# Cross-attention kernel: the last chunk of the probabilities is transposed first, with its 66 columns alone

## The chip, the cores and the metric

One core of one Trainium2 chip. The metric is the device time of one execution in microseconds (us), median of several runs. The kernel is written engine by engine, with semaphores set by hand: TensorE (PE) multiplies and transposes, ScalarE (ACT) and VectorE (DVE) work beside it and empty PSUM, SyncE (SP) issues the transfers.

## What is computed

One layer of a perceiver block on x (16 batches of 64 rows, 512 wide) and a context of 1601 keys a batch: cross-attention, self-attention, and a feed-forward part with ternary weights. Nearly all of the time is cross-attention, and the change lies in it:

```
q = layernorm(x) @ w_q.T + b_q ; k = ctx @ w_k.T + b_k ; v = ctx @ w_v.T + b_v     # 16 heads of 32
scores = where(mask == 0, -1e9, einsum('bhqd,bhkd->bhqk', q, k) / sqrt(32))
attn   = softmax(scores, axis=-1)                                                 # 64 x 1601 a head
x      = x + (einsum('bhqk,bhkd->bhqd', attn, v)) @ w_o.T + b_o
```

## The kernel before

The context of a batch is projected to keys kT and values v_sb with three products each of high and low halves (`split_products`, L374 to L383, called by `pe_fill`, L385). Such a piece of 12 matmuls, with 512, 322 or 256 columns in each, is called a fill; ACT or DVE empties each one from PSUM.

A batch is worked on in two phases s = 0 and 1, each for half of the heads; there are 32 phases. In each of them `pe_phase` (L412) takes four pieces of scores (L439, keys in four stretches of 402), and later four turns, `turn(0)` to `turn(3)` (L443 to L459). Between these stand fills for the other phase, so that PE has work while DVE caps and adds the mask (L670), ACT raises to exponentials (L599) and DVE divides by the sum (L678). The order is written out by hand on each engine; the semaphores alone tie the engines together.

A turn transposes the probabilities prob[i], 128 partitions (two heads of 64 rows) by 1608 keys, into probT[i], where the keys stand in partitions. That takes 13 chunks of 128 keys by two heads, so 26 transposes. In each, the chunk of prob (64 rows by 128 keys) is loaded as weights, and the identity of 64 columns is streamed against it. The two heads lie in different halves of the rows. Chunks 0 to 7 (part 0) go to PSUM banks 0 and 1, chunks 8 to 12 (part 1) to banks 2 and 3. After the last chunk of a part and head, `turned` is raised, and `lay` (L582) copies the part to probT: ACT for head 0, DVE for head 1, first part 0, then part 1. The last chunk, LAST = 12, has only 65 true keys (1536 to 1600, padded to 66); before, it too is transposed with 128 columns, the rest of which nothing uses: `weigh` (L461) takes 65 partitions of it.

What a turn waits for: its prob[i] (`prob_ready`); for i = 0 that all scores of the phase have been taken out of PSUM; for the others, that both engines have laid the turn before (`laid`). In a phase with s = 0 the fills between turns have 512 columns, 12 matmuls; with s = 1 the one between `turn(0)` and `turn(1)` has 256 columns. Last of all, in batch 15 with s = 1, output products (`fill2`, L931) stand where fills stood.

The lines that matter here:

```
PARTS = (range(0, 8), range(8, CH))
turn(0); fill(6); turn(1); fill(7); turn(2); fill(8); turn(3); fill(9)      # L506 to L513
eng.wait_ge(turned, per_batch(b, 32, 16 * s + 4 * i + 2 * part + h + 1))    # lay, ahead of each copy
```

Of the kernel before, what the change touches and what calls it, by code (L numbers as in the profile page):

```python
# [33 lines left out]
P = 128  # L34
B, S, D = 16, 64, 512
# [13 lines left out]
S2P = S2 + S2 % 2  # L49
# [3 lines left out]
HG = G // 2  # L53
# [11 lines left out]
LAST = CH - 1  # L65
# [31 lines left out]
PARTS = (range(0, 8), range(8, CH))  # L97
# [17 lines left out]
def chunk_rows(c):  # L115
    return min(P, S2 - P * c)
# [17 lines left out]
def build(nc, x, ctx, mask, xw_q, xb_q, xw_k, xb_k, xw_v, xb_v, xw_o, xb_o,  # L134
          aw_q, ab_q, aw_k, ab_k, aw_v, ab_v, aw_o, ab_o, rot_c, rot_s,
          w_gate, w_up, w_down, out):
    with ExitStack() as whole:
        def sem(name):
            return whole.enter_context(nc.semaphore(name))

        PS = whole.enter_context(nc.psum_tensor("PS", [P, 8, BANK], F32))
# [22 lines left out]
        ident = fixed.put("ident", [P, P])  # L164
# [41 lines left out]
        prob = [Area(turns_at + held * (i + 1)).put(f"prob{i}", [P, CH * P]) for i in range(4)]  # L206
# [112 lines left out]
        turned = sem("turned")  # L319
# [28 lines left out]
        def emptied_count(b, s, n):  # L348
            if s < 0:
                return emptied_at(b - 1, order_of(1, n))  # L350
            return emptied_at(b, order_of(s, n))
# [14 lines left out]
        def shares(b):  # L366

            return b % 2 == 1

        def per_batch(b, n, value):  # L370
            return b * n + value
# [13 lines left out]
        def pe_fill(pe, b, s, n, first=False, part_ready=None):  # L385

            kind, j, i = FILLS[s][n]
            if s == 1 and (kind, i) == ("k", 0) and not part_ready:
                ready = 2 * TILE_ORDER.index(j) + 2
                pe.wait_ge(hi_ready, per_batch(b, 2 * TILES, 2 * TILES + ready))  # L390
                pe.wait_ge(lo_ready, per_batch(b, 2 * TILES, 2 * TILES + ready))
            if not first or any(ALL_BANKS[order_of(s, m)] == ALL_BANKS[order_of(s, n)] for m in range(n)):
                pe.wait_ge(*bank_emptied(b, s, n))
            bank = bank_of(s, n)
            if kind == "k":
                g = HG * (1 - s) + i
                gs = slice(g * P, (g + 1) * P)
                mm = split_products(pe, PS[:, bank, 0:TILE_COLS[j]], [
                    (wk_hi[:, k, gs], wk_lo[:, k, gs], c_hi[j][:, k, :], c_lo[j][:, k, :]) for k in range(KC)], part_ready)
            elif i == LAST:  # L400
                pe.wait_ge(pair_hi_ready, shared_fills_saved(b) + 1)
                pe.wait_ge(pair_lo_ready, shared_fills_saved(b) + 1)
                mm = split_products(pe, PS[:, bank, :], [
                    (pair_hi[:, k, :], pair_lo[:, k, :], wv_hi[:, k, :], wv_lo[:, k, :]) for k in range(KC)])
            else:
                m = chunk_rows(i)
                cs = slice((i - TILE_C0[j]) * P, (i - TILE_C0[j]) * P + m)
                mm = split_products(pe, PS[0:m, bank, :], [
                    (c_hi[j][:, k, cs], c_lo[j][:, k, cs], wv_hi[:, k, :], wv_lo[:, k, :]) for k in range(KC)])
            mm.then_inc(filled, 1)  # L410

        def pe_phase(pe, b, s, fills, rows=None):  # L412

            def fill(n):
                if fills:
                    pe_fill(pe, b, s, n)

            def keys_emptied(j):

                for m in range(NF[1 - s]):  # L420
                    if FILLS[1 - s][m][0:2] == ("k", j):
                        pe.wait_ge(*emptied_count(b, s - 1, m))

            def scores(n):

                if n == 0:
                    pe.wait_ge(q_ready, per_batch(b, 2, s + 1))
                    pe.wait_ge(o_taken, per_batch(b, 2 * HG, HG * s + 1))
                    keys_emptied(0)
                else:  # L430
                    pe.wait_ge(capped, per_batch(b, 8 * SB, 4 * SB * s + 4 * n + 1))
                    if n in (1, 2):
                        keys_emptied(n)
                    else:
                        keys_emptied(3)
                for i in range(4):
                    for h in range(HG):
                        rows = slice(DK * i, DK * i + DK)
                        mm = pe.matmul(PS[S * h:S * h + S, i, 0:SW], q_now[rows, s, h, :],  # L439
                                       kT[rows, HG * s + h, n * SW:(n + 1) * SW], start=True, stop=True)  # L440
                mm.then_inc(qk_done, 1)

            def turn(i):  # L443

                pe.wait_ge(prob_ready, per_batch(b, 8, 4 * s + i + 1))
                if i == 0:
                    pe.wait_ge(capped, per_batch(b, 8 * SB, 4 * SB * (s + 1) + 1))
                else:
                    for e in ("act", "dve"):
                        pe.wait_ge(laid[e], per_batch(b, 16, 8 * s + 2 * i))  # L450
                for part in range(2):
                    for c in PARTS[part]:
                        for h in range(HG):
                            rows = slice(S * h, S * h + S)
                            at = (c - PARTS[part][0]) * S
                            mm = pe.transpose(PS[:, 2 * part + h, at:at + S], prob[i][rows, c * P:(c + 1) * P],  # L456
                                              ident[rows, rows])
                            if c == PARTS[part][-1]:
                                mm.then_inc(turned, 1)  # L459

            def weigh(h):  # L461

                if h == 0:
                    for e in ("act", "dve"):
                        pe.wait_ge(laid[e], per_batch(b, 16, 8 * (s + 1)))
                    if s == 0:
                        for phase, chunks in ((-1, EARLY_V[-3:]), (0, LATE_V[-2:])):
                            for m in range(NF[phase]):
                                if FILLS[phase][m][0] == "v" and FILLS[phase][m][2] in chunks:
                                    if FILLS[phase][m][2] < LAST or shares(b - 1):  # L470
                                        pe.wait_ge(*emptied_count(b, phase, m))
                        if not shares(b - 1):
                            pe.wait_ge(pair_moved, 16 * ((b + 1) // 2))
                        pe.wait_ge(end_there, 16 * (b + 1))
                g = HG * s + h
                for c in range(CH):
                    m = chunk_rows(c)
                    for i in range(4):
                        mm = pe.matmul(PS[DK * i:DK * i + DK, OB, S * h:S * h + S],  # L479
                                       v_sb[0:m, c, P * g + DK * i:P * g + DK * i + DK],  # L480
                                       probT[i][0:m, h, c, :], start=(c == 0), stop=(c == CH - 1))
                mm.then_inc(pv_done, 1)

            if rows:
                for n in range(SB):
                    scores(n)
                    rows(n)
                turn(0)
                rows(4, 0)
                turn(1)  # L490
                rows(4, 1)
                turn(2)
                rows(5, 0)
                turn(3)
                rows(5, 1)
                weigh(0)
                rows(6, 0)
                weigh(1)
                rows(6, 1)
                return  # L500
            for n in range(SB):
                scores(n)
                fill(n)
            fill(4)
            fill(5)
            turn(0)  # L506
            fill(6)
            turn(1)
            fill(7)
            turn(2)  # L510
            fill(8)
            turn(3)
            fill(9)  # L513
            if s == 0:
                fill(10)
                fill(11)
            weigh(0)
            fill(12 - 2 * s)
            weigh(1)
            for n in range(13 - 2 * s, NF[s]):  # L520
                if (s, n) != (1, SHARED_FILL) or shares(b):
                    fill(n)
# [1310 lines left out]
```

## Time and profile before

| | |
|---|---|
| median of 3 runs | 1856.29 us (1855.22 to 1857.21) |
| the profiled execution, its own time | 1857.42 us |
| its span, first to last instruction | 1855.3 us |
| PE busy in the span | 1823.4 us, 98% |
| PE weight loads, DVE, ACT busy | 1341.3, 1022.1, 750.7 us |
| granted clock of TensorE, mean | 1.000 |

In the profile, PE is TensorE's matmuls and PEld its weight loads, which run beside them. The own time of the profiled execution is 2.1 us over its span, and 1.1 us over the median of the runs. A matmul's time in the trace reaches from its start to when its result has left the array, so consecutive ones overlap: the pace is the distance between starts, not the duration.

### The profile page before, as it was taken

What the parts mean: (1) busy time and instruction counts of PE and PEld (TensorE: products, weight loads), DVE (VectorE), ACT (ScalarE), POOL (GpSimd) and SP (SyncE); (2) the same over time, 40 slices, a digit from 0 to 9 for tenths busy, and PEclk for the clock granted to TensorE, in tenths of its full rate; (3) what the DMA queues carried; (4) which work ended last, traced back from release to release, by engine and by line L of the source; (5) the groups of instructions that cost most, each with busy time, mean ns of one, the idle gap of its engine ahead of it and who ended that gap; (6) DMA issues with size and microseconds to landing.
All of it is one profiled execution on the core that took longest, in us unless ns stands there. A gap on an engine that the chain in (4) does not pass through costs nothing.

```text
span 1855.3 us, 46166 instructions
## 1 busy us (share of the span) xinstructions
PE 1823.4 (98%) x20564; PEld 1341.3 (72%) x20564; DVE 1022.1 (55%) x2447; ACT 750.7 (40%) x1147; POOL 53.6 (3%) x45
## 2 busy tenths in 40 slices
PE   7999999999999999999999999999999999999998
PEld 6777777777777777777777777777777776565544
DVE  5454545454555555555546464646454544665886
ACT  4243434343434343434334343434342432435465
POOL 0000000000000000000000000000000001161000
PEclk9999999999999999999999999999999999999999
DMA  7020201010101010101011011101110104434000
GB/s 208 1 72 10 73 2 58 24 58 16 58 22 57 19 46 27 55 28 47 27 47 36 24 50 33 50 24 50 33 50 25 50 4 154 154 115 122 2 17 29
DMA packets 76661, 91.74 MB, mean 49 GB/s; under 512 B 36657, under 2 KB 53041, under 8 KB 74801
## 3 DMA queue, kind: packets, MB, share of 16 engines
q1 hardware_dynamic: 76464, 88.80, 15.4%
q8 instruction: 162, 2.65, 0.6%
q14 instruction: 35, 0.28, 0.0%
HBM read 83.52 MB, written 4.19 MB: 47 GB/s over the span
## 4 chain that ended last, share of the span: by engine, by line
PE 95%; DVE 2%; issue 1%; ACT 1%; DMA 0%; SPq 0%; DVEq 0%
PE PS L380 24%; PE PS L381 21%; PE PS L382 20%; PE PS L456 7%; PE PS L931 6%; PE PS L439 6%; PE PS L479 6%; PE PS L962 3%; PE PS L1005 1%; PE PS L1024 0%; PE PS L1055 0%; DMA c_raw<-in_ctx 0%; PE PS L1036 0%; PE PS L997 0%; DVE prob L670 0%
## 5 line engine op out<-in xcount | busy, mean ns | idle before, releaser
L380 PE MATMUL PS<-c_hi,wk_hi 128*128 128x512 f32 (+2 forms) x1024 | 375.8, 367 | 9.6 <-DVE c_lo L1677 9.6
L381 PE MATMUL PS<-c_lo,wk_hi 128*128 128x512 f32 (+2 forms) x1024 | 355.9, 348 | 0.0
L382 PE MATMUL PS<-c_hi,wk_lo 128*128 128x512 f32 (+2 forms) x1024 | 352.6, 344 | 0.1
L541 ACT ACTIVATE kT<-PS,bk_col 128x512 f32<-128x512 f32 (+2 forms) x176 | 111.3, 633 | 534.8 <-PE PS L382 534.8
L380 PE MATMUL PS<-wv_hi,c_hi 128*128 128x512 f32 x768 | 314.5, 410 | 0.6 <-DVE kT L543 0.6
L670 DVE CUSTOM_DVE_ANT_0 prob<-PS,nmask,nmax 128x402 f32<-128x402 f32 x384 | 221.2, 632 | 155.8 <-issue 155.8
L381 PE MATMUL PS<-wv_lo,c_hi 128*128 128x512 f32 x768 | 304.8, 397 | 0.0
L382 PE MATMUL PS<-wv_hi,c_lo 128*128 128x512 f32 x768 | 301.2, 392 | 0.0
L380 PEld LDWEIGHTS PS<-c_hi,wk_hi 128*128 128x128 f32 x1024 | 193.0, 188 | 114.1 <-issue 53.8
L599 ACT ACTIVATE prob<-prob,nmax 128x1608 f32<-128x1608 f32 x128 | 208.4, 1632 | 18.1 <-DVE nmax L670 18.1
L382 PEld LDWEIGHTS PS<-c_hi,wk_lo 128*128 128x128 f32 x1024 | 193.5, 189 | 23.1
L381 PEld LDWEIGHTS PS<-c_lo,wk_hi 128*128 128x128 f32 x1024 | 193.9, 189 | 18.2 <-issue 0.2
L526 ACT ACTIVATE v_sb<-PS 128x512 f32<-128x512 f32 (+1 forms) x120 | 68.3, 597 | 279.8 <-PE PS L382 165.6
L380 PEld LDWEIGHTS PS<-wv_hi,c_hi 128*128 128x128 f32 x768 | 144.1, 188 | 38.6 <-DVE kT L543 0.9
L382 PEld LDWEIGHTS PS<-wv_hi,c_lo 128*128 128x128 f32 x768 | 144.2, 188 | 34.4
L381 PEld LDWEIGHTS PS<-wv_lo,c_hi 128*128 128x128 f32 x768 | 144.3, 188 | 27.5
L568 DVE TENSOR_TENSOR c_lo<-c_raw,c_hi 128x1024 fp32r<-128x1024 f32 (+2 forms) x126 | 118.6, 983 | 74.4 <-ACT c_hi L565 74.4
L526 ACT ACTIVATE probT<-PS 128x512 f32<-128x512 f32 (+1 forms) x256 | 118.1, 514 | 92.4 <-PE PS L456 91.1
L527 DVE COPY v_sb<-PS 128x512 f32<-128x512 f32 x80 | 55.2, 690 | 180.2 <-PE PS L382 180.1
L456 PEld LDWEIGHTS PS<-ident,prob 64*128 64x128 f32 x3328 | 114.3, 139 | 47.5 <-issue 39.9
L527 DVE COPY probT<-PS 128x512 f32<-128x512 f32 (+1 forms) x256 | 138.8, 584 | 15.1 <-PE PS L456 12.2
L678 DVE TENSOR_SCALAR prob<-prob,rinv 128x1608 f32<-128x1608 f32 x128 | 137.1, 1071 | 4.5
(195 smaller groups left out, 1826.4 us busy)
## 6 DMA issues: line engine op xcount, KB each, us to landing
c_raw<-in_ctx SPq DMA_DIRECT2D x31, 1024.0 KB, 5.3
c_raw<-in_ctx SPq DMA_DIRECT2D x16, 644.0 KB, 4.8
c_raw<-in_ctx SPq DMA_DIRECT2D x18, 512.0 KB, 4.2
raw<-in_w_gate SPq DMA_DIRECT2D x2, 2048.0 KB, 10.2
raw<-in_w_up SPq DMA_DIRECT2D x2, 2048.0 KB, 8.2
raw<-in_w_down SPq DMA_DIRECT2D x2, 2048.0 KB, 8.4
pair_raw<-in_ctx SPq DMA_DIRECT2D x16, 128.0 KB, 3.2
x_n<-in_x SPq DMA_DIRECT2D x1, 2048.0 KB, 12.4
```

The costliest lines, as they stand in the source:

```text
L380: pe.matmul(psum, lh, rh, start=(i == 0), stop=False)
L381: pe.matmul(psum, lh, rl, start=False, stop=False)
L382: last = pe.matmul(psum, ll, rh, start=False, stop=(i == n - 1))
L439: mm = pe.matmul(PS[S * h:S * h + S, i, 0:SW], q_now[rows, s, h, :], kT[rows, HG * s + h, n * SW:(n + 1) * SW], start=True, stop=True)
L456: mm = pe.transpose(PS[:, 2 * part + h, at:at + S], prob[i][rows, c * P:(c + 1) * P], ident[rows, rows])
L479: mm = pe.matmul(PS[DK * i:DK * i + DK, OB, S * h:S * h + S], v_sb[0:m, c, P * g + DK * i:P * g + DK * i + DK], probT[i][0:m, h, c, :], st ...
L526: return eng.activation(dst, src, ACT.Copy)
L527: return eng.tensor_copy(dst, src)
L568: eng.tensor_tensor(c_lo[j][:, ks, :], c_raw[j][:, ks, :], hi.bitcast(F32), ALU.subtract).then_inc(lo_ready, 1)
L599: act.activation(prob[i][:, 0:S2W], prob[i][:, 0:S2W], ACT.Exp, scale=-1.0, bias=nmax[:, i, SB - 1:SB], accum_out=rsum[:, i:i + 1]).then_i ...
L670: dve.tensor_tensor_reduce(prob[i][:, keys_of], PS[:, i, 0:SW], nmask[:, keys_of], 1.0, nmax[:, i, n - 1:n] if n else BIG, ALU.add, ALU.mi ...
L678: dve.tensor_scalar(prob[i][:, 0:S2W], prob[i][:, 0:S2W], rinv[:, i:i + 1], None, ALU.mult).then_inc(prob_ready, 1)
```

## The change

In a turn, the chunks are taken in the order 12, 0, 1, ... 11 in place of 0 to 12. A chunk's columns end at S2P = 1602, so chunk 12 is loaded as 66 columns and writes 66 partitions. Part 0 is reported after chunk 7 as before, part 1 after chunk 11 in place of chunk 12. Banks and places in them stay, and so do all other instructions.

```
-                for part in range(2):
-                    for c in PARTS[part]:
-                        for h in range(HG):
-                            rows = slice(S * h, S * h + S)
-                            at = (c - PARTS[part][0]) * S
-                            mm = pe.transpose(PS[:, 2 * part + h, at:at + S], prob[i][rows, c * P:(c + 1) * P],
-                                              ident[rows, rows])
-                            if c == PARTS[part][-1]:
-                                mm.then_inc(turned, 1)
+                for c in [LAST, *range(LAST)]:
+                    part = 0 if c in PARTS[0] else 1
+                    for h in range(HG):
+                        rows = slice(S * h, S * h + S)
+                        at = (c - PARTS[part][0]) * S
+                        keys = slice(c * P, min((c + 1) * P, S2P))
+                        mm = pe.transpose(PS[0:keys.stop - keys.start, 2 * part + h, at:at + S], prob[i][rows, keys],
+                                          ident[rows, rows])
+                        if c in (PARTS[0][-1], LAST - 1):
+                            mm.then_inc(turned, 1)
```

PE's order at the first turn of the loop (batch 0, s = 0), before. A row is line, operation, out<-in and the output's size, "x" the count in a row:

```order
L380 MATMUL PS<-wv_hi,c_hi_56 128x512
L381 MATMUL PS<-wv_lo,c_hi_56 128x512
L382 MATMUL PS<-wv_hi,c_lo_64 128x512
L456 MATMUL PS<-ident,prob_88 128x64 x26
L380 MATMUL PS<-wv_hi,c_hi_56 128x512
```

And the same place with the change:

```order
L380 MATMUL PS<-wv_hi,c_hi_56 128x512
L381 MATMUL PS<-wv_lo,c_hi_56 128x512
L382 MATMUL PS<-wv_hi,c_lo_64 128x512
L457 MATMUL PS<-ident,prob_88 66x64 x2
L457 MATMUL PS<-ident,prob_88 128x64 x24
L380 MATMUL PS<-wv_hi,c_hi_56 128x512
```

The two transposes of chunk 12 have moved from the end of the 26 to their head, and their output has 66 partitions. It is so in all 128 turns.

## Rows read from the trace of the kernel before

**Rows 1.** The page, busy time of each engine: us (share of the span) xinstructions.
```profile
PE 1823.4 (98%) x20564; PEld 1341.3 (72%) x20564; DVE 1022.1 (55%) x2447; ACT 750.7 (40%) x1147; POOL 53.6 (3%) x45
```

**Rows 2.** The page, the chain that ended last: shares by engine and by line.
```profile
PE 95%; DVE 2%; issue 1%; ACT 1%; DMA 0%; SPq 0%; DVEq 0%
PE PS L380 24%; PE PS L381 21%; PE PS L382 20%; PE PS L456 7%; PE PS L931 6%; PE PS L439 6%; PE PS L479 6%; PE PS L962 3%; PE PS L1005 1%; PE PS L1024 0%; PE PS L1055 0%; DMA c_raw<-in_ctx 0%; PE PS L1036 0%; PE PS L997 0%; DVE prob L670 0%
```

**Rows 3.** L456 alone, both its forms: durations in ns min/median/max.
```profile
L456 PEld LDWEIGHTS PS<-ident,prob x3328: 134/140/143, 105.8 to 1588.7; 64*128 64x128 f32 x196
L456 PE MATMUL PS<-ident,prob x3328: 221/222/273, 105.8 to 1588.8; 64*128 64x64 f32 x196
```

**Rows 4.** Timeline of PE around a turn with s = 0: start us, us, operation.
```profile
300.74 0.40 PE L381 MATMUL PS<-wv_lo,c_hi 128*128 128x512 f32 x1
300.97 0.39 PE L382 MATMUL PS<-wv_hi,c_lo 128*128 128x512 f32 x1
301.29 1.03 PE L456 MATMUL PS<-ident,prob 64*128 64x64 f32 x26
302.25 0.50 PE L380 MATMUL PS<-wv_hi,c_hi 128*128 128x512 f32 x1
...
305.23 1.03 PE L456 MATMUL PS<-ident,prob 64*128 64x64 f32 x26
```

**Rows 5.** Timeline of that turn's first 2, 4 and 8 transposes, in narrow windows.
```profile
301.29 0.28 PE L456 MATMUL PS<-ident,prob 64*128 64x64 f32 x2
...
301.29 0.34 PE L456 MATMUL PS<-ident,prob 64*128 64x64 f32 x4
...
301.29 0.47 PE L456 MATMUL PS<-ident,prob 64*128 64x64 f32 x8
```

**Rows 6.** Other forms with idle or changed array ahead of some: durations min/median/max.
```profile
L479 PE MATMUL PS<-probT,v_sb x6656: 216/219/244, 125.4 to 1595.8; 128*32 128x64 f32 x180, 65*32 65x64 f32 x16
...
L1024 PE MATMUL PS<-k,q x512: 217/217/265, 1677.1 to 1731.2; 32*64 32x64 f32 x171
...
L931 PE MATMUL PS<-aw_xo,featT x64: 592/592/697, 1560.3 to 1600.8; 128*128 128x512 f32 x64
...
L1036 PE MATMUL PS<-ident,p x64: 272/273/329, 1680.5 to 1735.9; 128*128 128x128 f32 x64
```

**Rows 7.** Weight loads of those forms: durations min/median/max.
```profile
L479 PEld LDWEIGHTS PS<-probT,v_sb x6656: 106/110/113, 125.4 to 1595.8; 128*32 128x32 f32 x180, 65*32 65x32 f32 x16
...
L1024 PEld LDWEIGHTS PS<-k,q x512: 127/133/133, 1677.1 to 1731.1; 32*64 32x64 f32 x171
...
L1771 PEld LDWEIGHTS PS<-ident,any_rep x2: 183/184/186, 83.4 to 83.5; 64*128 64x128 f32 x2
```

**Rows 8.** Timeline of all engines around turn(1) with s = 1, batch 2.
```profile
343.08 1.63 ACT L599 ACTIVATE prob<-prob,nmax 128x1608 f32<-128x1608 f32 x1
...
344.03 1.08 DVE L527 COPY probT<-PS 128x512 f32<-128x512 f32 x2
...
344.70 0.91 ACT L526 ACTIVATE probT<-PS 128x512 f32<-128x512 f32 x2
...
345.35 0.28 PE L382 MATMUL PS<-c_hi,wk_lo 128*128 128x256 f32 x1
```

**Rows 9.** Timeline, three more turns ahead of which PE waits: first and last phase.
```profile
110.80 1.02 PE L456 MATMUL PS<-ident,prob 64*128 64x64 f32 x26 [0.99 <-DVE probT L527]
...
1578.59 1.02 PE L456 MATMUL PS<-ident,prob 64*128 64x64 f32 x26 [1.08 <-DVE prob L678]
...
1582.25 1.02 PE L456 MATMUL PS<-ident,prob 64*128 64x64 f32 x26 [0.73 <-DVE probT L527]
```

**Rows 10.** Timeline, the copies behind the turn of rows 4.
```profile
302.04 0.60 ACT L526 ACTIVATE probT<-PS 128x512 f32<-128x512 f32 x1
302.07 0.69 DVE L527 COPY probT<-PS 128x512 f32<-128x512 f32 x1
```

**Rows 11.** Timeline of PE at that turn(1): a narrow window.
```profile
345.71 0.30 PE L456 MATMUL PS<-ident,prob 64*128 64x64 f32 x3
```

## The prediction

> **What bounds the kernel now.** I read the page first. PE is busy for 98% of the span, the other engines for 55% at most [rows 1], and the chain that ended last is PE for 95% of it, with the transposes of L456 as 7% [rows 2]. So a nanosecond taken from PE's path counts, unless PE waits for another engine soon after. Next I read L456 by itself: 3328 transposes, which is 128 turns of 26, of 222 ns each, and some of up to 273 ns [rows 3]. Where the long ones stand is the point of this case.
>
> The timeline of one turn shows its build. A turn of 26 reaches over 1.03 us [rows 4]. In narrow windows its first two end 0.28 us after its start, the first four after 0.34, the first eight after 0.47 [rows 5]. So transposes come in pairs, one for each head, a pair each 0.0625 us, and 0.28 + 12 x 0.0625 gives the 1.03 us. A lone transpose takes 0.222 us, yet the first pair ends only after 0.27 to 0.28: in each turn the first pair is some 50 ns longer than all others (273 against 222 [rows 3]). The reader is to see in this the first weight load: from the second pair on, the next weights are loaded while the pair before streams, but nothing covers the first load. The fill ahead doesn't cover it either: the last matmul of the fill starts at 300.97, fills pace at 0.23 us, and the turn starts at 301.29, so 0.09 us after the fill has streamed [rows 4]; PE uses its array as 128*128 there and as 64*128 in the turn, and the loads of the new form start only then.
>
> **Does what is exposed go with the columns?** Other forms show the same step between median and maximum [rows 6]: 32 columns of weights 219 to 244, so 25 ns (L479); 64 columns 217 to 265, so 48 ns (L1024); 128 columns 592 to 697, so 105 ns (L931). That is 0.75 to 0.82 ns a column, through zero. Transposes of 128 columns show half of it, 51 ns here [rows 3] and 56 ns at L1036 [rows 6], so 0.40 to 0.44 ns a column. Their weight load is also shorter: 140 ns [rows 3] against 184 ns for the same 64x128 when it is no transpose (L1771 [rows 7]); 110 and 133 ns for 32 and 64 columns [rows 7] are 0.72 ns a column.
>
> **The change part by part.** It adds no instruction and no wait, and moves nothing on other engines.
> (a) *66 columns in place of 128, in first place.* 62 columns fewer in the load that nothing covers, at 0.40 to 0.44 ns: 25 to 27 ns. I take 25 ns a turn, by L456's own rows.
> (b) *128 columns in the place that chunk 12 had.* The last pair's load lies beside the streaming of the pair before, now as before: nothing. That 66 columns in last place would have brought nothing either, follows from the same cover.
> (c) *Part 0 is reported one pair later*: plus 62, less 25, so 37 ns later from the turn's start; part 1 comes 25 ns earlier. The copies behind a turn start at 302.04 and 302.07, take 0.6 and 0.7 us for part 0 [rows 10] and some 0.4 for part 1, so they end near 303.2; the next turn starts at 305.23 [rows 4]. A cover of 2 us, where a fill of 512 columns stands between. If it were gone, the price would be 37 ns a turn.
> (d) *Where PE waits anyway, the gain is lost.* With s = 1, turn(1) comes after a fill of only 256 columns. Its last matmul starts at 345.35 [rows 8], such a fill paces at 0.12 us, but the turn starts at 345.71 [rows 11]. It waits for ACT's copies of turn(0), which run from 344.70 to 345.61, and these start when the exponential of 343.08 to 344.71 is out of the way [rows 8], not when the transposes are done (DVE has begun its own copies at 344.03). That chain hangs on the scores, not on turn(0), so what turn(0) gains is waited away. It is so in 15 phases; the first phase has one such wait of 0.99 us before its turn(1), the last phase one of 0.73 [rows 9]. The 1.08 us ahead of the last phase's turn(0) [rows 9] absorbs nothing, as no turn stands between it and the scores. So 17 turns of 128 bring nothing, 111 do. These waits end later than part 0's report, so (c) costs nothing there.
>
> The sum: 111 x 25 ns = 2.8 us. The profiled execution goes from 1857.42 to 1854.6 us; it stood 1.1 us above the median. From the median, 1856.29 - 2.8 = **1853.5 us**. Bounds: 111 x 24 = 2.7, and 128 x 27 = 3.5 us, if nothing is absorbed. About 0.2% is what a measurement of this kernel can tell from no change, 3.7 us, so this gain lies under it.
>
> The Trainium skill (TensorE: Matmul & The Clock Gate, LDWEIGHTS) has another price: a load takes its columns divided by 1.2 GHz, whatever its rows. By it 62 columns are 52 ns, and 111 turns an estimated 5.7 us. The rows disagree for transposes: the whole 128 columns expose only 51 ns. For the ordinary forms the 105 ns of L931 agree with it.
>
> **The rivals.**
> *A. No gain.* The exposed 50 ns may be a fixed cost of a transpose's first load, or PE's start after the change of form. Against: with other forms it goes with columns through zero [rows 6]. For: no transpose with fewer than 128 columns stands in the trace. Time 1856.3.
> *B. Twice the gain.* The loads of the two heads share a path, and both shrink, or the first load vanishes altogether: at most the whole 50 ns, 111 x 50 = 5.6 us, time 1850.7. Against: the first pair's two transposes end together, 0.28 us after the start [rows 5], which leaves no room for two loads one behind the other. The page's rule above would come out here.
> *C. Slower, by a second change of form.* If a transpose of 66 columns made PE set up its array otherwise than one of 128, each turn would have one more change, between the first pair and the second: 0.09 us as at the turn's start [rows 4], and an exposed load of 128 columns, 0.05 us, less the 0.025 gained. That is 0.115 x 111 = 12.8 us, time 1869. It decides as soon as it costs more than 25 ns. Against: the form 64*128 has room for 66 columns, and a 64*64 one has not; L479's last chunk has 65 rows of weights in place of 128 and shows no longer maximum than 244 [rows 6].
> *D. Slower, by two passes.* An ordinary f32 product is carried out twice (L479 has 104 records for 52 products), a transpose once. If 66 columns lost the transpose's mode, the first pair would take one pace more, 62 ns, and the load would expose as much as now: 111 x 62 = 6.9 us, time 1863.
>
> The Trainium skill (TensorEngine Tiling (Array Packing), Key Properties and Available Configurations) says that a change of tiling mode drains the engine, while another tile of the same mode does not, and that widths are 128, 64 or 32 columns. The 0.09 us at the turn's start agree. By that list 66 columns stay in the mode of 128, so it speaks against C; a mode made for 66 columns would give C's 1869.
>
> **How the numbers follow.** The forecast has 0.74, A 0.12, B 0.07, C and D together 0.07. Within the forecast, the median of other runs may differ by about 1 us, as those shown do, so a gain of 2.8 is read as over 3.7 us in some 15 of 100 cases. Faster by over 0.2%: 0.74 x 0.15 + 0.07, so 0.18. Slower: 0.07 and a little for the spread, 0.08. Within: 0.74. The range leaves out C, D and most of B: from 1856.29 - 3.5 - 1.0 = 1851.8 up to A with 0.6 of spread, 1856.9.
>
> **What would show each step.** Right: the maximum of the long transposes falls from 273 to about 248 ns with 256 forms of 66 columns; their load takes about 113 ns, not 140; a turn reaches over 1.00 us in place of 1.03; 3328 transposes; at turn(1) with s = 1 the wait is 25 ns longer after the short fill; the copies of part 0 start 37 ns later from the turn's start. Wrong: a gap or a long transpose between the first and the second pair (C), 3584 records (D), 273 ns as before (A), a turn 50 ns shorter (B). The forecast also falls if turns shorten as said but PE waits elsewhere, as ahead of scores.

## The result and the profile after

The changed kernel takes 1854.1 us (median of 22 runs, 1851.4 to 1856.1), the kernel before took 1857.05 us, measured beside it (22 runs). The ratio is 0.9985, 95% interval 0.9979 to 0.9991: 2.9 us less, between 1.7 and 3.9. In two later comparisons the same kernel stood at 0.9990 (0.9981 to 0.9999) and 0.9979 (0.9970 to 0.9988). The span of the profiled execution is 1852.9 us, 2.4 under that of before.

The page of the changed kernel, busy time and the chain that ended last; L457 is now the line of the transposes:

```profile
PE 1819.6 (98%) x20555; PEld 1337.8 (72%) x20564; DVE 1022.5 (55%) x2447; ACT 750.9 (41%) x1147; POOL 53.6 (3%) x45
...
PE 95%; DVE 2%; issue 1%; ACT 1%; DMA 0%; SPq 0%; DVEq 0%
PE PS L380 24%; PE PS L381 21%; PE PS L382 20%; PE PS L457 6%; PE PS L932 6%; PE PS L439 6%; PE PS L480 6%; PE PS L963 3%; PE PS L1006 1%; PE PS L1025 0%; PE PS L1056 0%; DMA c_raw<-in_ctx 0%; PE PS L1037 0%; DVE prob L671 0%; PE PS L998 0%
```

Nothing has changed its place: PE sets the end as before [rows 1, 2]. (Nine of 20564 matmul records are missing.) The transposes by themselves, as in [rows 3]:

```profile
L457 PEld LDWEIGHTS PS<-ident,prob x3328: 107/140/143, 105.0 to 1585.2; 64*128 64x128 f32 x181, 64*66 64x66 f32 x15
L457 PE MATMUL PS<-ident,prob x3328: 215/223/246, 105.0 to 1585.2; 64*128 64x64 f32 x181, 64*66 64x64 f32 x15
```

The longest transpose is 246 ns, where it was 273. The shortest load is 107 ns, where it was 134. There are still 3328 transposes. (The counts of forms are of a sample of them.)

PE's timeline of a turn with s = 0, whole and in narrow windows, as in [rows 4, 5]:

```profile
296.22 1.00 PE L457 MATMUL PS<-ident,prob 64*66 64x64 f32 x26
...
296.22 0.25 PE L457 MATMUL PS<-ident,prob 64*66 64x64 f32 x2
...
296.22 0.31 PE L457 MATMUL PS<-ident,prob 64*66 64x64 f32 x4
```

The turn reaches over 1.00 us in place of 1.03. Its first pair ends after 0.25 us in place of 0.28, the second again 0.06 later: the first pair alone became shorter. Over all 128 turns of the trace, the median distance from the first transpose's start to the last one's is 775 ns; it was 803. So a turn gained 28 ns. The ends of matmuls in the trace are modelled, so this distance between starts is the firmer reading. From the first pair to the second it is 85 ns, where it was 112, and 62 from there on, as before.

The copies of part 0 behind a turn start later from its start, as forecast: ACT's at 782 to 784 ns in place of 747 to 749 (medians of turn(1) to turn(3) with s = 0).

The turn(1) with s = 1 of the same batch as in [rows 8, 11]:

```profile
342.20 1.00 PE L457 MATMUL PS<-ident,prob 64*66 64x64 f32 x26
342.30 1.63 ACT L600 ACTIVATE prob<-prob,nmax 128x1608 f32<-128x1608 f32 x1
...
343.24 1.08 DVE L528 COPY probT<-PS 128x512 f32<-128x512 f32 x2
...
343.92 0.91 ACT L527 ACTIVATE probT<-PS 128x512 f32<-128x512 f32 x2
...
344.53 0.28 PE L382 MATMUL PS<-c_hi,wk_lo 128*128 128x256 f32 x1
...
344.93 1.00 PE L457 MATMUL PS<-ident,prob 64*66 64x64 f32 x26
```

From the fill's last matmul to the turn it is 393 ns in the median (344.53 to 344.93 here), where it was 368: 25 of the 28 ns that turn(0) gained are waited away, while ACT's exponential and copies run.

Whole phases show both. The first scores of s = 0 and of s = 1 in batch 9, then of s = 1 in batch 10 and of s = 0 in batch 11; before:

```profile
941.47 0.59 PE L439 MATMUL PS<-kT,q_now 32*64 32x402 f32 x8
...
988.14 0.59 PE L439 MATMUL PS<-kT,q_now 32*64 32x402 f32 x8
...
1084.47 0.59 PE L439 MATMUL PS<-kT,q_now 32*64 32x402 f32 x8
...
1131.30 0.59 PE L439 MATMUL PS<-kT,q_now 32*64 32x402 f32 x8
```

and in the changed kernel:

```profile
939.13 0.59 PE L439 MATMUL PS<-kT,q_now 32*64 32x402 f32 x8
...
985.68 0.59 PE L439 MATMUL PS<-kT,q_now 32*64 32x402 f32 x8
...
1081.81 0.59 PE L439 MATMUL PS<-kT,q_now 32*64 32x402 f32 x8
...
1128.57 0.59 PE L439 MATMUL PS<-kT,q_now 32*64 32x402 f32 x8
```

A phase with s = 0 went from 46.67 to 46.55 us, 120 ns for four turns. One with s = 1 went from 46.83 to 46.75 in the shortest of its kind (from 46.83 to 46.76 in these rows), and by 80 ns too in the batches where it lasts 49.6 us: so three turns. 16 x 0.12 + 15 x 0.08 is 3.1 us, which agrees with the 2.9 us measured.

### The profile page after: what moved, and what is told of

Read it like the earlier page. It is cut to its first block, busy times and chain, and to the rows that moved or that the text cites. A ratio compares the mean times of both kernels' runs of the same rounds, so it can differ in the third digit from the quotient of the medians.

```text
span 1852.9 us, 46157 instructions
## 1 busy us (share of the span) xinstructions
PE 1819.6 (98%) x20555; PEld 1337.8 (72%) x20564; DVE 1022.5 (55%) x2447; ACT 750.9 (41%) x1147; POOL 53.6 (3%) x45
## 4 chain that ended last, share of the span: by engine, by line
PE 95%; DVE 2%; issue 1%; ACT 1%; DMA 0%; SPq 0%; DVEq 0%
PE PS L380 24%; PE PS L381 21%; PE PS L382 20%; PE PS L457 6%; PE PS L932 6%; PE PS L439 6%; PE PS L480 6%; PE PS L963 3%; PE PS L1006 1%; PE PS L1025 0%; PE PS L1056 0%; DMA c_raw<-in_ctx 0%; PE PS L1037 0%; DVE prob L671 0%; PE PS L998 0%
## 5 line engine op out<-in xcount | busy, mean ns | idle before, releaser
L457 PEld LDWEIGHTS PS<-ident,prob 64*128 64x128 f32 (+1 forms) x3328 | 110.8, 137 | 47.9 <-issue 40.5
```

Of the source, the lines that this page charges most:

```text
L457: mm = pe.transpose(PS[0:keys.stop - keys.start, 2 * part + h, at:at + S], prob[i][rows, keys], ident[rows, rows])
```

## The experiments

Distances between starts are medians over the 128 turns, read from the trace.

**The order alone.** Chunk 12 first, with 128 columns:

```
-                        keys = slice(c * P, min((c + 1) * P, S2P))
+                        keys = slice(c * P, (c + 1) * P)
```

> Only the order of the change is kept: chunk 12 is transposed first, with all 128 columns. Theory (the gain is the narrower first load, and the order alone brings nothing): the first transposes of a turn are as long as before, 272 to 273 ns, the 26 starts reach over 803 ns as before, and the time is that of the kernel before within 0.1%. Rival (the order itself helps, for example as part 1's bank is opened early or as part 0's copies start later): the time stays near the changed kernel's, 2.9 us below before.

Ratio 1.0001 (0.9992 to 1.0010). L457 in its trace:

```profile
L457 PE MATMUL PS<-ident,prob x3328: 221/222/275, 102.2 to 1586.7; 64*128 64x64 f32 x196
```

The maximum is 275 ns, the 26 starts reach over 802. So the order brings nothing by itself. The later report of part 0 costs nothing either, though it comes a whole pace later here: ACT's first copy starts some 809 ns after the turn's start, where it was 747.

**The width alone.** Chunk 12 last, as in the kernel before, with 66 columns:

```
                 for part in range(2):
                     for c in PARTS[part]:
...
-                            mm = pe.transpose(PS[:, 2 * part + h, at:at + S], prob[i][rows, c * P:(c + 1) * P],
+                            keys = slice(c * P, min((c + 1) * P, S2P))
+                            mm = pe.transpose(PS[0:keys.stop - keys.start, 2 * part + h, at:at + S], prob[i][rows, keys],
```

> Only the width of the change is kept: the old order, with chunk 12 last and 66 columns. Theory (a load behind the first one is covered by the streaming of the pair before): the last two loads take about 108 ns instead of 140, but the 26 starts reach over 803 ns as before, and the time is that of before within 0.1%. Rival (the pace of a pair is set by its load, so 66 columns pay anywhere): the last pair starts up to 27 ns earlier, 775 to 780 ns in all, and the time falls by up to 2.9 us.

Ratio 0.9993 (0.9983 to 1.0002). L457:

```profile
L457 PEld LDWEIGHTS PS<-ident,prob x3328: 108/139/143, 105.4 to 1588.4; 64*128 64x128 f32 x180, 64*66 64x66 f32 x16
L457 PE MATMUL PS<-ident,prob x3328: 216/223/275, 105.4 to 1588.5; 64*128 64x64 f32 x180, 64*66 64x64 f32 x16
```

The loads are short, but the first transposes are as long as before and the 26 starts reach over 803 ns: the pace inside a turn doesn't care, as expected. The theory missed a small thing: the narrow transpose itself is 6 ns shorter (216 against 222), and the fill behind it starts 146 ns after it, not 153. A phase with s = 0 is 67 ns shorter than before, one with s = 1 some 60. In batch 9:

```profile
941.48 0.59 PE L439 MATMUL PS<-kT,q_now 32*64 32x402 f32 x8
...
988.08 0.59 PE L439 MATMUL PS<-kT,q_now 32*64 32x402 f32 x8
```

In that phase the four turns, each up to the start of the fill behind it, make up 29 of the 67 ns, about four times 7. The other 38 lie in the fills behind them: a fill of 12 matmuls with 512 columns takes 2977 to 2983 ns or 2995 to 2997, and which turns have the longer one behind them differs from kernel to kernel; here none takes the longer time, where two did before. What decides this isn't shown. All phases together would bring 2.0 us, where the changed kernel's bring 3.1; the interval of the time allows from nothing to 3.2. So by the trace the narrow chunk in last place brings some two thirds of what it brings in first place, but in the turns themselves only a quarter (29 ns in this phase, where the changed kernel's turns gain 109).

**About half as wide.** 34 columns of chunk 12, first; this kernel leaves out the rest of the keys of that chunk:

```
-                        keys = slice(c * P, min((c + 1) * P, S2P))
+                        keys = slice(c * P, min((c + 1) * P, P * LAST + 34))
```

> The changed kernel with 34 columns of chunk 12 in place of 66; the other 32 keys of that chunk are not transposed, their places keep what PSUM held. Theory (what is exposed goes with the columns, 128 give 50 ns and 66 give 23): the first transposes take about 222 + 12 = 234 ns, and the 26 starts reach over about 762 ns, 13 less than in the changed kernel. Rival (a fixed part remains, or narrow loads are bound by something else): 245 ns and 775 ns as with 66 columns.

One run, 1850.0 us. L457:

```profile
L457 PEld LDWEIGHTS PS<-ident,prob x3328: 92/139/143, 103.5 to 1581.3; 64*128 64x128 f32 x181, 64*34 64x34 f32 x15
L457 PE MATMUL PS<-ident,prob x3328: 213/223/230, 103.5 to 1581.4; 64*128 64x64 f32 x181, 64*34 64x64 f32 x15
```

The first transposes take 228 to 230 ns, some 5 less than expected, and the 26 starts reach over 763, as expected. A narrow transpose is itself a little shorter, where its load is covered: 216 ns at 66 columns (the experiment with the width alone), and 213 at 34 (the minimum here, of first transposes behind a wait; 66 columns show 215 in that place). Over those, a first load exposes 51 ns at 128 columns (273 less 222), 29 at 66 (245 less 216) and 15 at 34 (228 less 213): 0.40 to 0.44 ns a column, through zero. The distance from the first pair to the second is 112, 85 and 69 ns. The columns loaded and the partitions written shrink together in all these kernels, so no run tells which of the two makes the transpose itself shorter.

**64 columns, which is another form of the array.** The build sets the array as 64 rows by 64 columns for this chunk, and 64 by 128 for the others. This kernel leaves out the last key:

```
-                        keys = slice(c * P, min((c + 1) * P, S2P))
+                        keys = slice(c * P, min((c + 1) * P, P * LAST + 64))
```

> The changed kernel with 64 columns of chunk 12 in place of 66, so that its form of the array becomes 64*64 while that of the other chunks stays 64*128; the last key and the padding are not transposed. Rival C of the prediction as a price: if a change of form between the first pair and the second makes PE finish and start anew, the distance from the first pair to the second grows from 85 ns to some 0.2 us (0.09 at the change and 0.05 for an exposed load of 128 columns more), the 26 starts reach over about 0.89 us, and the run is some 13 us longer than the changed kernel. If a change between forms of the same row width costs nothing, it is 775 ns and the changed kernel's time.

One run, 1856.7 us, span 1854.5. L457, and a turn of its timeline:

```profile
L457 PE MATMUL PS<-ident,prob x3328: 212/222/245, 105.2 to 1587.1; 64*128 64x64 f32 x181, 64*64 64x64 f32 x15
...
296.65 0.99 PE L457 MATMUL PS<-ident,prob 64*64 64x64 f32 x26
```

From the first pair to the second it is 82 ns (85 with 66 columns), the turn reaches over 773. Neither a gap nor a second exposed load stands between the pairs: inside the turn, a change from 64 columns to 128 at the same 64 rows costs nothing here. Rival C was priced at 0.115 us a turn, the price of the change from the fills' 128*128; that price doesn't hold for this one. The single run lies 2.6 us over the changed kernel's 1854.1, a little more than the highest runs of that kernel lie over its medians (1.8 to 2.3). A part of it shows in the trace: a phase with s = 0 takes 46.57 us, 27 ns more than with 66 columns. The turns are shorter, but all four fills behind them take the longer of the two times named above, so a cost of the form there, some 0.4 us in all, isn't ruled out.

**Chunk 12 twice at the head.**

```
-                for c in [LAST, *range(LAST)]:
+                for c in [LAST, LAST, *range(LAST)]:
```

> The changed kernel with chunk 12 transposed twice at the head of each turn (28 transposes, the output is the same). Theory (from the second pair on a pair's pace is the streaming of its 64 columns, whatever its load): the turn grows by one pace, 62 ns, so the 28 starts reach over 837 ns, and the run is about 111 x 62 = 6.9 us longer than the changed kernel. Rival (the pace is set by the load): the second narrow pair costs only about 35 ns, so 810 ns in all.

One run, 1858.6 us. Two turns of its timeline:

```profile
295.01 1.06 PE L457 MATMUL PS<-ident,prob 64*66 64x64 f32 x28
298.97 1.06 PE L457 MATMUL PS<-ident,prob 64*66 64x64 f32 x28
```

The 28 starts reach over 834 ns, 59 more than 26 do. From the second narrow pair to the next pair it is 56 ns, from there on about 62. So the second narrow pair costs nearly a whole pace, not the 35 ns of the rival: the load doesn't set the pace, and its exposed part is saved in first place alone. That the streaming of the 64 columns sets it would fit, but no run varied them. The 6 ns less are the narrow transpose's own. The shortest phases grew by 233 and 140 ns, 6.0 us in 16 batches, where 6.9 was expected; the single run stood 4.2 us over the changed kernel's median. With s = 1 the wait ahead of turn(1) takes in what turn(0) lost, as it took in what it gained: the distance fell from 393 to 337 ns.

**Taking the wait away, first try.** ACT copies turn(0) ahead of the exponential of prob[2], in phases with s = 1; once on the changed kernel, once on the one before:

```
-            raise_exp(2)
             if s == 1:
                 lay("act", act, b, s, 0)
+            raise_exp(2)
```

> The changed kernel; in phases with s = 1 ACT now copies turn(0) out of PSUM before it raises prob[2] to exponentials, not after. Theory (PE's wait ahead of turn(1) with s = 1 is the exponential in front of ACT's copies, and it swallows what turn(0) gains): the distance from the fill to turn(1) falls from 393 ns to about 240, in 15 phases, which is 2.3 us, and turn(0)'s own 28 ns come back in it. About 1851.8 us where the changed kernel takes 1854.1, so 5 us or 0.28% under before. Rival (the exponential is then late, and turn(2), which needs prob[2] and the copies of turn(1), waits instead): turn(2)'s distance grows beyond 327 ns and the time stays at or above the changed kernel's.

> The kernel before with the same edit on ACT. Theory: the distance to turn(1) falls from 368 ns to about 210 + 30 = 240, in 15 phases: 1.9 us under before, so about 1855 us. With no wait left to absorb it, the narrow first load is worth 126 x 28 ns = 3.5 us between this kernel and the one before it in this call, where it was worth 3.1 us without the edit. Rival: turn(2) waits, and the time is that of before or more.

Ratios 1.0025 (1.0014 to 1.0036) and 1.0042 (1.0029 to 1.0055): both slower than the kernel before. PE's timeline of the first one, in a phase with s = 1:

```profile
345.91 0.28 PE L382 MATMUL PS<-c_hi,wk_lo 128*128 128x256 f32 x1
346.12 1.00 PE L457 MATMUL PS<-ident,prob 64*66 64x64 f32 x26
...
352.86 0.31 PE L382 MATMUL PS<-c_hi,wk_lo 128*128 128x322 f32 x1
353.36 1.00 PE L457 MATMUL PS<-ident,prob 64*66 64x64 f32 x26 [0.20 <-DVE probT L528]
```

Ahead of turn(1) the distance fell from 393 to 210 ns, 30 further than expected, so that wait was indeed the exponential. But the exponential of prob[2] is late, DVE with it, and turn(3) now waits: 0.50 us after its fill here, 1.1 us in every second batch, where it was 0.24. The rival was right about the time, though it named turn(2). ACT also can't begin its copies until the turn is over.

**Taking the wait away, second try.** ACT empties fill(4) behind its copies of turn(0), not ahead of the exponential, so nothing is later than it was but that one fill:

```
-            empty(4)
+            if s == 0:
+                empty(4)
             raise_exp(2)
             if s == 1:
                 lay("act", act, b, s, 0)
+                empty(4)
```

> The changed kernel; in phases with s = 1 ACT empties fill(4) behind its copies of turn(0) in place of ahead of prob[2]'s exponential, so both that exponential and the copies come 0.46 us earlier, and the exponential of prob[3] stands where it stood. Theory (ACT's chain ahead of the copies is what turn(1) with s = 1 waits for, and that wait swallows turn(0)'s gain): the distance to turn(1) falls from 393 ns to 210, in 15 phases, no other turn's distance grows, and the phase with s = 1 gets 0.15 us shorter: 15 x 0.154 = 2.3 us under the changed kernel in the same call, 0.28% under the kernel before. Rival (as with the exchange tried earlier, the wait comes up again at a later turn or fill, for example because fill(8) needs the bank that fill(4) held): a distance at turn(2), turn(3) or a fill grows, and the time does not fall.

> The same edit on the kernel before, chunk 12 last and with 128 columns. Theory: the distance to turn(1) with s = 1 falls from 368 ns to 210; 15 x 0.129 = 1.9 us under the kernel before. Between this kernel and the last one the narrow first load is then worth 28 ns in all but 2 of 128 turns, 3.5 us, and a phase with s = 1 differs by 4 x 28 = 111 ns, where it differed by 80 without the edit. Rival: it differs by 80 still, so turn(0)'s gain is lost for another reason.

On the changed kernel: 1850.98 us, ratio 0.9964 (0.9950 to 0.9978). On the kernel before: 1854.29 us, ratio 0.9986 (0.9977 to 0.9995). The first one's timeline of PE in a phase with s = 1, and the first scores of such a phase and of the next:

```profile
342.13 0.28 PE L382 MATMUL PS<-c_hi,wk_lo 128*128 128x256 f32 x1
342.35 1.00 PE L457 MATMUL PS<-ident,prob 64*66 64x64 f32 x26
...
1077.88 0.59 PE L439 MATMUL PS<-kT,q_now 32*64 32x402 f32 x8
...
1124.43 0.59 PE L439 MATMUL PS<-kT,q_now 32*64 32x402 f32 x8
```

The same scores in the second one:

```profile
1081.70 0.59 PE L439 MATMUL PS<-kT,q_now 32*64 32x402 f32 x8
...
1128.37 0.59 PE L439 MATMUL PS<-kT,q_now 32*64 32x402 f32 x8
```

The wait is gone in both (210 ns ahead of turn(1)) and comes up at no other turn. Without it, a phase with s = 1 gains 46.67 - 46.55, so 0.11 to 0.12 us by the narrow first load, where it gained 0.08 with the wait: turn(0)'s 28 ns are back. I expected 111 ns. This rests on the phases in the traces: the two medians differ by 3.3 us, where 3.5 was expected, but with the wait in place the medians of the same comparison differ by 3.8, so the times are too rough to show it. The edit itself was worth more than I had said, 2.6 us on the changed kernel where 2.3 was expected, and 3.1 on the one before where 1.9 was. In the trace of the changed kernel a phase with s = 1 is 0.21 us shorter, not 0.154. I had taken 30 ns off, as if the turn behind the wait reached further; it doesn't (776 ns with the wait, 773 without). The last 24 ns lie in the fills. The version with both edits is the fastest that computes the whole layer, 0.36% under the kernel before.

**The changed kernel again,** beside these:

> The changed kernel itself, for a comparison on the same chip: 2.9 us under before.

> The changed kernel itself, for a comparison on the same chip: 2.9 us under before.

It took 1854.41 and 1853.55 us, 2.0 and 3.8 us under the kernel before, measured beside it.

## Why the prediction was right, and where it was off

1. *The first pair's weight load is exposed, nothing else in a turn.* Right. Width in first place shortens the turn by 28 ns, a second narrow pair costs 59 ns, and 128 columns in first place change nothing. One detail was read too widely: not in each turn are both first transposes 50 ns longer. In 17 turns, those behind a wait (18 in the changed kernel), head 0's load starts some 30 ns ahead of its transpose, not 2, and that transpose takes only 243 ns (215 with 66 columns). It fits that the extra time is the load's; such a turn still reaches as far as the others, because head 1's first transpose keeps its time.
2. *62 columns are worth 25 to 27 ns, 25 taken.* Mis-sized a little: 28 ns, by the traces; the time, 1.7 to 3.9 us less, can't tell the two apart. The exposed load fell from 51 to 29 ns, so 22, at the foreseen 0.40 to 0.44 ns a column. The other 6 ns come from the narrow transpose, which is shorter even where its load is covered; the step had no term for it.
3. *66 columns in last place would bring nothing.* This half of step (b) failed by the trace. The load is covered as said, but the narrow transpose is 6 ns shorter and the fill behind it starts 7 ns sooner, and phases are 60 to 67 ns shorter. The time doesn't settle it: the ratio was 0.9993, with an interval that reaches from 0.9983 to just over 1. The statement looked at the load alone, not at the transpose's own end, and not at the fills.
4. *Part 0's report one pair later costs nothing.* Right: the order alone stood at 1.0001, and the copies came 35 to 37 ns later with the change, as forecast. The cover of 2 us holds for turn(1) and turn(2) with s = 0 alone; behind turn(0) with s = 0 ACT's last copy ended only 0.52 us ahead of the next turn (0.49 with the change), and behind turn(2) with s = 1 it was 0.6 to 0.9. All are far more than 37 ns.
5. *17 turns of 128 bring nothing because PE waits anyway.* Right in mechanism and size for the 15 phases: the distance ahead of turn(1) with s = 1 grew by 25 ns, and when the wait was removed the phase's gain went from 80 to 113 ns. For the waits of the first and the last phase no run was made.
6. *The sum.* 2.8 us forecast, 2.9 us measured; 111 x 28 is 3.1. That the first two lie so close is partly luck, as the interval is some 1.1 us to either side, and three comparisons gave 2.0, 2.9 and 3.8. The phases in the traces are what confirms the size. The forecast of 1853.5 itself stood on a median of 3 runs of the kernel before, 0.8 us under the one of 22.
7. *The rivals.* A (a fixed cost) falls with 51, 29 and 15 ns at 128, 66 and 34 columns. B (the whole 50 ns) falls with 28. 62 columns changed the load's own duration by 32 ns (140 to 108 in the median). By the Trainium skill (TensorE: Matmul & The Clock Gate, LDWEIGHTS), columns divided by 1.2 GHz, it would be an estimated 52; for these transposes the trace doesn't agree. C did not come, and the experiment with 64 columns shows that I had priced it wrongly: the 0.09 us seen between 128*128 and 64*128 don't come with every change of form. The Trainium skill (TensorEngine Tiling (Array Packing), Key Properties) says that changing the mode drains the engine; between 64*64 and 64*128 this trace shows no drain, with 82 ns from the first pair to the second. D did not come: 3328 records.

## What to carry to other kernels

Where PE changes its form of work, look at the first instruction of the new stretch. Here its weight load was covered by nothing, so the narrowest operand belongs there; read the price of a column from the first and the later instructions of the same and of other forms. Multiply such a gain only by the places after which the engine does not wait for another; a place ahead of a wait gives nothing until that wait is gone. And when an engine's copy is late, move aside the work that nobody waits for soon (here the emptying of one fill), not the work that feeds the next step.

## What the runs showed of the hardware that was not expected

- Weights of 64 columns ahead of weights of 128, both 64 rows: 82 ns from the first pair to the second, no more than with 66 columns (85 ns). From 128*128 to 64*128 the start comes some 0.09 us late [rows 4]. The fills behind the turns that begin with 64 columns took the longer of their two times, 2995 ns in place of 2979.
- A transpose with 66 columns of weights is 6 ns shorter than one of 128 (216 against 222) even with its load covered, and lets the next matmul of another form start 7 ns sooner (146 against 153).
- A fill of the same 12 matmuls takes either some 2979 or some 2996 ns, and which of the two stands behind a given turn differed between kernels that differ in the turns alone. Over a phase this came to as much as 38 ns, more than the narrow transpose's own part. Why isn't shown.
- Behind a wait, head 0's first weight load lies some 30 ns ahead of its transpose, and the transpose takes 243 ns in place of 272 (215 in place of 245 with 66 columns).
